# Slice gathering on one core: which engine multiplies the exponentials by the inverse totals

### What does this kernel compute?

```python
xm = (x @ W_x.T + b_x).reshape(B, N, H, P).transpose(0, 2, 1, 3)      # H = 8 heads
sw = jax.nn.softmax((xm @ W_slice.T + b_slice) / temp, axis=-1)       # G = 64 slices a head
snorm = sw.sum(2)
st = jnp.einsum('bhnc,bhng->bhgc', fx, sw) / (snorm + 1e-05)[..., None]
```

### Which lines change?

The multiplication leaves VectorE's `divide` and becomes an instruction of GpSimd in a loop of its own. A new semaphore `inv_ready` tells GpSimd that the inverse of a pair is there. VectorE now waits, before it writes `inv`, until GpSimd has done the pair two back. GpSimd waits for the inverse, for the store of the pair two back, and for the gather of the pair two back. The wait of VectorE for its own reciprocal is gone.

```diff
+    inv_ready = st.sem("inv_ready")
...
+        @block.gpsimd
+        def _(pool):
+            with pool.Fori(0, pairs // 2) as i:
+                for b in range(2):
+                    u = 2 * i + b
+                    pool.wait_ge(inv_ready, u + 1)
+                    pool.wait_ge(sw_stored[b], 16 * (i + 1))
+                    pool.wait_ge(gathered_pair, u + 3)
+                    nc.gpsimd.tensor_tensor(heads(sw[:, b, :]), heads(e[:, b, :]), bcast_mid(inv[:, b, :], G), ALU.mult).then_inc(sw_ready, 1)
...
             def divide(u, b):
                 dve.wait_ge(exped, u + 3)
                 own(nc.vector.tensor_reduce(total[:, b, :], heads(e[:, b, :]), AX.X, ALU.add))
-                own(nc.vector.reciprocal(inv[:, b, :], total[:, b, :]))
-
-                dve.wait_ge(sw_stored[b], 8 * u + 16 - 8 * b)
-                dve.wait_ge(gathered_pair, u + 3)
-                nc.vector.tensor_tensor(heads(sw[:, b, :]), heads(e[:, b, :]), bcast_mid(inv[:, b, :], G), ALU.mult).then_inc(sw_ready, 1)
+                dve.wait_ge(sw_ready, u + 1)
+                nc.vector.reciprocal(inv[:, b, :], total[:, b, :]).then_inc(inv_ready, 1)
...
-            steps(dve, step, own, 3)
+            steps(dve, step, own, 2)
```

### Where does the old version spend its time?

One profiled execution on the slowest core, in us unless ns is written; L12 is line 12 of the kernel. 1 busy time (PEld: TensorE's weight loads), 2 busy tenths in 40 slices (PEclk: granted clock), 3 DMA queues, 4 the chain that ended last, 5 costly groups with the idle time before them and its releaser, 6 DMA issues. The chain is left out here.

```text
span 1315.3 us, 15763 instructions
## 1 busy us (share of the span) xinstructions
PE 1110.4 (84%) x4685; PEld 611.2 (46%) x4685; DVE 829.4 (63%) x1197; ACT 594.4 (45%) x1047; POOL 143.2 (11%) x152
## 2 busy tenths in 40 slices
PE   2878899985985479579998999819999999399998
PEld 1333334443653378423333333303333333299998
DVE  4433444446983612688887888667888887655552
ACT  3444332135860112354444444326777775225544
POOL 0000000000000001000000000001122121064563
PEclk9999999997997579779999999959999999759999
DMA  8999999935231064000000000010000000600000
GB/s 298 418 420 421 418 419 420 379 133 175 112 128 32 0 229 146 9 1 0 0 1 1 0 0 0 0 68 8 10 10 8 10 10 4 281 1 16 16 16 17
DMA packets 46305, 152.43 MB, mean 116 GB/s; under 512 B 5111, under 2 KB 23161, under 8 KB 37818
## 3 DMA queue, kind: packets, MB, share of 16 engines
q1 hardware_dynamic: 45002, 147.74, 29.0%
q0 software_dynamic: 1264, 4.20, 1.0%
HBM read 137.24 MB, written 14.68 MB: 116 GB/s over the span
## 5 line engine op out<-in xcount | busy, mean ns | idle before, releaser
L441 PE MATMUL gcn_acc<-gcnp_cols,gcnp_y 128*128 128x512 f32 x512 | 229.8, 606 | 43.9 <-DMA gcnp_cols<-in_adjT 42.2
L1404 PE MATMUL att_psum<-att1p_z,keep_x 128*128 128x512 f32 x512 | 241.3, 615 | 15.5 <-DVE att1p_z L1382 15.5
L1628 PE MATMUL att_acc<-att2p_z,att2p_fj 128*128 128x512 f32 x512 | 226.4, 603 | 6.9 <-DVE att2p_z L1600 6.9
L1600 DVE SCALAR_TENSOR_TENSOR att2p_z<-att2p_above,att2p_tokj,masked_mask 128x1024 f32<-128x1024 f32 x128 | 168.3, 1315 | 48.4 <-PE att_acc L1628 40.7
L1575 ACT ACTIVATE att2p_above<-attn_r_rows,att2p_tokj 128x1024 f32<-128x1024 f32 x128 | 158.7, 1241 | 79.1 <-DVE att2p_z L1600 72.9
L1371 ACT ACTIVATE att1p_z<-attn_r_rows,attn_token 128x2048 f32<-128x2048 f32 x64 | 133.8, 2094 | 132.7 <-PE att_psum L1404 129.9
L441 PEld LDWEIGHTS gcn_acc<-gcnp_cols,gcnp_y 128*128 128x128 f32 x512 | 97.3, 194 | 175.9 <-issue 171.8
L1382 DVE SCALAR_TENSOR_TENSOR att1p_z<-att1p_z,attn_token,masked_mask 128x2048 f32<-128x2048 f32 x64 | 150.4, 2350 | 18.3 <-ACT att1p_z L1371 18.2
L1404 PEld LDWEIGHTS att_psum<-att1p_z,keep_x 128*128 128x128 f32 x512 | 93.7, 193 | 137.4 <-issue 97.0
L1628 PEld LDWEIGHTS att_acc<-att2p_z,att2p_fj 128*128 128x128 f32 x512 | 89.8, 190 | 143.6 <-DVE att2p_z L1600 79.7
L357 ACT ACTIVATE gcnp_rows<-gcnp_rows 128x1344 f32<-128x1344 f32 (+7 forms) x56 | 75.8, 1354 | 148.9 <-DMA gcnp_rows<-in_adj 148.3
(11 more groups left out here) (320 smaller groups left out, 1013.1 us busy)
## 6 DMA issues: line engine op xcount, KB each, us to landing
gcnp_cols<-in_adjT SPq DMA_DIRECT2D x64, 1024.0 KB, 10.5
masked_mask<-in_L_ffn_WrT SPq DMA_DIRECT2D x2, 4112.0 KB, 17.8
sw_scratch<-slig_sw SPq DMA_DIRECT2D x16, 512.0 KB, 2.7
slis_sw<-sw_scratch SPq DMA_DIRECT2D x16, 512.0 KB, 5.4
gcnp_rows<-in_adj SPq DMA_DIRECT2D x12, 672.0 KB, 9.1
gcnp_rows<-in_adj SPq DMA_DIRECT2D x8, 928.0 KB, 9.9
gcnp_rows<-in_adj SPq DMA_DIRECT2D x8, 800.0 KB, 11.4
gcnp_rows<-in_adj SPq DMA_DIRECT2D x8, 688.0 KB, 8.0
```

The source lines that it names most:

```text
L441: last = nc.tensor.matmul(acc[:, c, :], y[:, t % 2, :], cols[:, 2 * (t % 2) + k // 4, (c % 4) * BANK:(c % 4 + 1) * BANK], start=t == 0, st ...
L1404: last = nc.tensor.matmul(core.psum[:, ACC_BANKS[half][k], :], core.x[:, j, :], z[:, n % RING, k * BANK:(k + 1) * BANK], start=j == 0, sto ...
L1600: nc.vector.scalar_tensor_tensor(out=z[:, c % 2, :], in0=above[:, c % 2, :], scalar=tokj[:, b, HIGH:HIGH + 1], in1=column(core.mask[:, :, ...
L1628: last = nc.tensor.matmul(acc[:, 2 * c + k, :], fj[:, b, :], z[:, c % 2, k * BANK:(k + 1) * BANK], start=False, stop=False)
```

### What were the times without the change?

| | before |
|---|---|
| median of 3 runs | 1316.1 us |
| profiled execution's own time | 1316.98 us |
| span of the profiled execution | 1315.3 us |
| TensorE busy over the span | 1110.4 us, 84% |
| VectorE busy | 829.4 us, 63% |
| ScalarE busy | 594.4 us, 45% |
| GpSimd busy | 143.2 us, 11% |
| `normalise`'s operation to the last gather, this stage | about 318 to 395 us of the span |
| multiplication `sw = e * inv`, VectorE, line 655 | 16 of 1225 ns |
| gather matmuls, line 700 | 256 of 276 ns |
| exponentials, line 615 | 256 of 371 ns |

### Faster or slower?

New time over old: 1.0032, so close to no change.

The changed kernel takes 1321.84 us (median of 22 runs, 1318.72 to 1328.69) against 1317.03 us for the kernel before (22 runs in the same sessions): 4.8 us more between the medians, a ratio of 1.0032 with a 95% interval of 1.0017 to 1.0047, or 2.2 to 6.2 us. It is slower by a third of a per cent.

What follows compares the result with a forecast made beforehand. VectorE was taken to bound the slice gathering, TensorE right behind; with GpSimd's product colliding with normalisations, 0.8 us a step over 14 to 15 pairs gave 12 us, plus about 1 at the tail: 1328 us, range 1317 to 1334.

Steps and rivals of the forecast that it cites:

- its own two terms, 12 and about 1: Slice gathering: 12 us from steps 0.8 us longer over 14 to 15 pairs, and about 1 us more at the end.
- VectorE's relief: Slice gathering: 1.22 us of multiplication and 0.2 us of waiting off VectorE, alone worth at most some 5 us over 16 pairs.
- a way over two pairs: Slice gathering: path from reciprocal through product and gather to next reciprocal, 9.3 us or 4.7 a pair, cancelling the gain.
- the sum of a step, 5.5 us: Slice gathering: one normalisation, GpSimd's product, second normalisation, then maximum, sum and reciprocal; about 5.5 us, 0.8 over before.
- 14 to 15 pairs: Slice gathering: number of pairs taken to carry the 0.8 us loss, 12 us in all.
- The tail: End of slice gathering: the last product is slower and nothing hides it, about 1 us more.
- The ways to the other side: Slice gathering: cases ending not slower or milder, 1314 or 1320 us; chances 0.04 faster, 0.28 within 0.5%.
- A stage without collision: Slice gathering: normalisations finish before GpSimd asks or do not collide with it; about 1314 us.
- TensorE's floor: Slice gathering: TensorE's own limit, right behind VectorE, at about 4.4 us a pair.
- The milder case: Slice gathering: GpSimd only waits for both normalisations; a pair takes 4.9 us, the kernel 1320 us.

### Why was the prediction right in its mechanism and wrong in its size?

The prediction said 1328 us, 12 us more than the 1316.1 us it started from (its own two terms, 12 and about 1, make 13); the two kernels run side by side differ by 4.8 us between medians, ratio 1.0032. The forecast direction was right, the size more than twice too large. It held a loss of over 0.5% for the likeliest, with 0.68, and a third of a per cent was measured, to which it had given 0.28.

**The main cause of the slowdown.** While GpSimd makes the product, one of the two normalisations that VectorE issues right behind the reciprocal is shut out until the product ends. In twelve steps the pair of normalisations takes 2.0 to 2.3 us instead of 0.60. In eight of them the first is the long one, with 1.76 to 2.07 us, in four the second, with 1.92 to 1.97; alone each takes 0.34. VectorE works through its list in order and has no gap left but at a turn of its loop, so its step becomes 5.05 or 5.15 us, 5.39 where the loop turns, against 4.70, and the ten steady intervals of the stage go from 47.0 to 51.7 us. Cutting the product in four pieces made the product 0.4 us slower and the ten intervals 2.8 us faster, 48.9 us. With a pair normalised by one instruction, the steps in which it was shut out took 5.07 us and those in which it wasn't 4.44. Without the normalisations the changed kernel needs 46.8 us for the ten.

**Why VectorE's relief brought nothing.** The prediction said that the product stays on a way over two pairs, reciprocal, product, gather, next products, maximum, sum, reciprocal, and put it at 4.7 us a pair. Without the normalisations, with nothing left to collide, the changed kernel takes 4.68 us a pair, with VectorE busy 29 of 50 us. The kernel before, stripped in the same way, takes 4.29 with TensorE busy all the time. So the 1.42 us that VectorE was relieved of (1.22 of multiplication, 0.2 of waiting) could not shorten the stage even in the best case. The way itself was named rightly; that its number fits so closely is in part luck. It was 7.1 us plus 2.15 for the product; measured it is 9.36 us with a product of 1.90, so the rest takes 7.46: the product was put 0.25 us too high and the rest 0.36 too low.

**The step that failed: the sum of a step, 5.5 us.** It was 0.25 for the reciprocal, 0.25 for the first normalisation, 2.15 for the product, 0.3 for the second normalisation and 1.33 + 1.25 for the rest. The rest was right (1.32 + 1.25), but from the start of the reciprocal to the maximum it takes not 2.95 us: it is 2.58 in a step whose first normalisation is shut out and 2.47 in one whose second is. The product was scaled from an addition of 514 elements, 1.09 us, in proportion, to 2.15 us; it took 1.90. In proportion is too much where a part of an instruction's time is fixed: a quarter of the product takes 0.61 us and not 0.48. That is 0.25 us a step. The other 0.1 to 0.2 us lies in the order. The forecast had one normalisation pass, then the product, then the second. In eight of the twelve steps both stand behind the product, which begins 0.41 us after the start of the reciprocal (0.57 where VectorE's loop turns) and not 0.50. In the four others the forecast order holds, but the maximum begins at the product's end and not 0.3 us behind it. The added time a pair was 0.47 us on average, not 0.83.

**The step that failed as well: 14 to 15 pairs.** Twelve steps have a collision, but only the ten steady intervals carry a loss that stays. While the pipeline fills, one interval is 0.45 us longer and the one ahead of it 0.56 shorter (together 10.5 and 10.4 us); at the end only one more pair of normalisations is left and it gets through (12.8 and 13.0 us for the last three). Ten times 0.47 is 4.7 us; 14.5 times 0.83 was 12.

**The tail** was put at about 1 us, and is 0.8: 4.1 to 4.9 us from the last reciprocal to the first copy.

**The ways to the other side.** A stage without collision was put at TensorE's floor, 1314 us, against the prediction's own way of 4.7 us a pair. That time was too low: without the normalisations the way through GpSimd sets 4.68 us, not TensorE's 4.29, so a kernel without collision would at best be level with the one before. The milder case, GpSimd waiting for both normalisations, named 4.9 us and 1320 us, closer to the time measured, but its mechanism is not what the trace shows: VectorE waits. That its number lies nearer is chance.

That transposes wait for late tokens is not the cause: with the tokens normalised two pairs ahead these waits fell from 11.7 to 1.7 us, and a step still took 5.03 us.

The Trainium skill, "SBUF — State Buffer", section "Who interferes with whom", says that GpSimd and VectorE share one pair of ports, that a `tensor_scalar` may take both of VectorE's pairs, and that the loser is blocked for the whole instruction of the other. The traces agree with "for the whole instruction": 2.07 us at the longest for a normalisation of 0.34 beside a product of 1.90, and 0.79 us beside pieces of 0.61. That ports are what the two meet at is the page's account; no run here shows it. The same section has `tensor_reduce` never contend on trn2. With the normalisation moved behind the maximum the two lie side by side in full, and both keep their time:

```profile
362.39 1.90 POOL L613 TENSOR_TENSOR slig_sw<-slig_e,slig_inv 128x1024 f32<-128x1024 f32 x1 [3.68 <-DVE slig_inv L664]
...
363.00 1.23 DVE L657 TENSOR_REDUCE slig_neg_top<-slig_logits 128x16 f32<-128x1024 f32 x1 [0.93 <-PE slig_logits L702]
```

All 15 maxima of that trace from 317 us on take 1.22 to 1.23 us (1223 to 1225 ns), and no product over 1.90. This maximum reads PSUM. For the sum, which reads SBUF, the longest overlap in any trace is 0.60 us, beside one of the four pieces; it kept its 1.22 us.

**What stays open.** No run had both tiles normalised properly, in their place, and free of the collision, so the 46.8 us without normalisations is the nearest thing to the time without it. Moving them behind the maximum took the collision away and gained only 1.0 us of the ten intervals, because they then lay on the way over two pairs, with 2.03 us from maximum to sum instead of 1.32. Each stage time is one trace's. In device time no variant is clear of the changed kernel itself: 1321.5 us with the product in four pieces and 1321.1 without normalisations, against 1318.4 for the kernel before in the same session, so none of the remedies is shown to save time in the kernel as a whole.

### What carries over to other kernels?

Before work is moved to GpSimd, look at what VectorE issues right behind the hand-over: here an engine that came to it 1.29 us sooner lost 1.74 us to being shut out, and its busy time went up and not down (46.9 to 47.5 of 50 us). Follow the moved operation's result as well, over as many steps of the pipeline as its way spans, since an operation that stays on such a way is worth its slower time on the new engine even when it left the busiest one. And count the steps in which both engines really meet: here twelve steps of 16 had a collision, and ten intervals of 15 carried the loss.

### What did the runs show of the hardware?

- GpSimd multiplied 128x1024 float32 by a broadcast operand in 1.90 us, where VectorE took 1.23. A piece of 128x256 takes 0.61 us as a median, four in a row 2.32: the time does not grow in proportion to the size. An estimate from these numbers puts the fixed part of an instruction at 0.18 us ((4 x 0.61 - 1.90) / 3), or 0.14 by the row of four.
- A short lead does not secure VectorE's turn. Where the single 128x256 normalisation was recorded as started 0.07 us before the product, it was shut out and took 2.12 us (starts at 345.34 and 345.41); with a lead of 0.22 us it took 0.41, and the product was the one that grew, from 1.90 to 1.95 us. The traces of four kernels agree (the changed kernel, the lookahead with the normalisation in place, the product in pieces, the single instruction): 21 normalisations with a recorded lead of 0.05 to 0.09 us were shut out, and 25 with a lead of 0.11 to 0.38 us got through. These are recorded starts, and GpSimd's are rough in a profile.
- Between two normalisations issued back to back GpSimd can get in: in the changed kernel in four of twelve steps. In the other eight it was in ahead of both, in six of them although the first was recorded 0.08 to 0.09 us sooner.
- From the start of VectorE's reciprocal to the start of the product that waits for it 0.41 us pass, and 0.57 in every second step, where GpSimd's loop of two turns. This sets the lead: in the steady steps 0.08 to 0.09 us and 0.24 to 0.25, so that the first normalisation is shut out in the one kind and passes in the other. (Where VectorE's loop turns, the product leads.)
- A turn of VectorE's loop costs nothing visible before (all ten steady intervals 4.69 to 4.71 us), and 0.24 to 0.34 us after (5.39 instead of 5.15 or 5.05 us at 342.20 and at 362.94). Why it is hidden before isn't shown; there the multiplication of 1.22 us stands between the reciprocal and the normalisation.
